# A decoder kernel: context by key halves, the first feed-forward by token halves, low parts beside the convolution on VectorE

**Trace summary.** One profiled execution on the slowest core, in us unless ns is written; L12 is line 12 of the kernel. 1 busy time (PEld: TensorE's weight loads), 2 busy tenths in 40 slices (PEclk: granted clock), 3 DMA queues, 4 the chain that ended last, 5 costly groups with the idle time before them and its releaser, 6 DMA issues.

```text
span 2408.3 us, 36414 instructions
## 1 busy us (share of the span) xinstructions
PE 2155.8 (90%) x12528; PEld 1981.5 (82%) x12528; DVE 1076.1 (45%) x1728; ACT 961.1 (40%) x1623; POOL 784.4 (33%) x576
## 2 busy tenths in 40 slices
PE   4699999999765889689999999969999999999997
PEld 3688888888654778578888888869999999999987
DVE  8465666556456278435555666555510003000032
ACT  2255655455442244334555555442222223111132
POOL 4433332233333633422333323222222222222234
PEclk9799999999777978789999999979999999999999
DMA  4355455445321100254554545311112111111123
GB/s 152 119 136 141 131 143 152 117 131 139 106 65 31 38 8 0 80 176 126 136 141 133 143 133 156 110 54 61 61 62 61 61 53 61 61 61 61 61 70 98
DMA packets 127576, 230.56 MB, mean 96 GB/s; under 512 B 40024, under 2 KB 77144, under 8 KB 127384
## 3 DMA queue, kind: packets, MB, share of 16 engines
q1 hardware_dynamic: 127512, 229.71, 33.2%
HBM read 174.12 MB, written 55.53 MB: 95 GB/s over the span
## 4 chain that ended last, share of the span: by engine, by line
PE 75%; DVE 9%; POOL 7%; issue 4%; ACT 4%; DMA 1%; SPq 1%; POOLq 0%; DVEq 0%; ACTq 0%
PE psS L310 13%; PE psS L312 13%; PE psS L311 13%; PE psO L1638 5%; PE psJ L310 4%; PE psJ L311 4%; PE psJ L312 4%; PE psS L1595 3%; POOL cT_lo L511 3%; PE psT L310 2%; PE psT L311 2%; PE psT L312 2%; PE psT L1624 2%; PE psS L1624 2%; DVE psS L1162 1%
## 5 line engine op out<-in xcount | busy, mean ns | idle before, releaser
L703 POOL TENSOR_TENSOR fw_lo<-raw,fw_hi 128x1024 fp32r<-128x1024 f32 x96 | 235.1, 2451 | 551.4 <-ACT fw_hi L968 551.4
L310 PE MATMUL psS<-hid_hi,fw_hi 128*128 128x400 f32 x1152 | 398.2, 346 | 3.4 <-DVE hid_lo L1521 2.9
L312 PE MATMUL psS<-hid_hi,fw_lo 128*128 128x400 f32 x1152 | 399.0, 346 | 0.0
L311 PE MATMUL psS<-hid_lo,fw_hi 128*128 128x400 f32 x1152 | 398.6, 346 | 0.0
L518 POOL TENSOR_TENSOR pT<-p,pT 128x600 fp32r<-128x600 f32 x112 | 165.2, 1475 | 644.2 <-ACT pT L788 644.2
L1162 DVE TENSOR_REDUCE psS<-psS 100x1 f32<-100x722 f32 x256 | 234.7, 917 | 194.9 <-PE psS L1595 194.2
L1521 DVE TENSOR_TENSOR hid_lo<-h_act,hid_hi 128x800 fp32r<-128x800 f32 x32 | 40.8, 1343 | 528.1 <-ACT hid_hi L1057 528.1
L310 PE MATMUL psJ<-cT_hi,wk_hi 128*128 128x362 f32 (+1 forms) x512 | 190.2, 371 | 65.7 <-POOL cT_lo L511 39.2
L310 PEld LDWEIGHTS psS<-hid_hi,fw_hi 128*128 128x128 f32 x1152 | 217.3, 189 | 7.0 <-DVE hid_lo L1521 4.7
L312 PEld LDWEIGHTS psS<-hid_hi,fw_lo 128*128 128x128 f32 x1152 | 218.7, 190 | 0.0
L311 PEld LDWEIGHTS psS<-hid_lo,fw_hi 128*128 128x128 f32 x1152 | 217.2, 189 | 0.0
(11 more groups left out here) (318 smaller groups left out, 4573.7 us busy)
## 6 DMA issues: line engine op xcount, KB each, us to landing
kS<-k_parts SPq DMA_DIRECT2D x384, 180.5 KB
raw<-ffn_dram SPq DMA_DIRECT2D x96, 512.0 KB, 3.5
k_parts<-kst SPq DMA_DIRECT2D x64, 362.0 KB, 3.2
k_parts<-kst SPq DMA_DIRECT2D x64, 360.0 KB, 2.8
ctx_raw<-ctxT_dram SPq DMA_DIRECT2D x32, 361.0 KB, 3.9
ctx_late<-ctxT_dram SPq DMA_DIRECT2D x28, 361.0 KB, 3.8
qS<-q_parts SPq DMA_DIRECT2D x192, 50.0 KB, 2.2
q_parts<-qst SPq DMA_DIRECT2D x16, 400.0 KB, 2.5
```

What stands on the lines that cost most here:

```text
L310: nc.tensor.matmul(out, st[0], mv_[0], start=first, stop=False)
L311: nc.tensor.matmul(out, st[0], mv_[1], start=False, stop=False)
L312: return nc.tensor.matmul(out, st[1], mv_[0], start=False, stop=last)
L703: nc.gpsimd.tensor_tensor(fw.lo[:, e, :], raw[:, e, :], fw.hi[:, e, :], ALU.subtract)\
```

**Old kernel.**

| | before |
|---|---|
| median of 3 runs | 2411.67 us (2410.17 to 2414.68) |
| the profiled execution's own time | 2410.11 us |
| its span | 2408.3 us |
| granted TensorE clock, mean | 0.927 |
| TensorE (PE) busy | 2155.8 us (90%) |
| VectorE (DVE) busy | 1076.1 us (45%) |
| ScalarE (ACT) busy | 961.1 us (40%) |
| GpSimd (POOL) busy | 784.4 us (33%) |
| share of TensorE in the chain of waits that ended last | 75% |

**Task.**

```python
def _L0_attn_ref(x, lmlg, theta, last_conv_init):   # a long convolution over the leading axis
    c = exp(-exp(lmlg)) * exp(1j * theta)
    filt = c[None, :] ** n
    conv = ifft(fft(filt) * fft(x))[:seq_len]
    return (conv + last_conv_init * filt * c).real * x

def _L0_xattn_ref(query, bank, ...):                # 16 heads of 32 channels
    q, k, v = heads(query @ Wq + bq), heads(bank @ Wk + bk), heads(bank @ Wv + bv)
    attn = softmax(q k^T / sqrt(32))
    return (attn v) @ Wo + bo

def _L0_ffn_ref(x, U1, V1, b1, U2, V2, b2):         # 512 -> 128 -> 2048 -> 128 -> 512
    return (gelu((x @ U1) @ V1 + b1) @ U2) @ V2 + b2

def _L1_attn_ref(x, Wq, Wk, Wv, Wo, gn_weight, gn_bias):
    # retention: rotary q and k, decayed scores without a softmax, a norm per head, Wo
def _L1_xattn_ref(x, y, pad_mask, Wq, Wkv, Wproj, bproj):   # as above, with masked keys
def _L1_ffn_ref(...):                                # gated, then two 2048 x 2048 layers, then back to 512

x = layernorm(x + L0_attn(x)); x = layernorm(x + L0_xattn(x, ctx)); x = layernorm(x + L0_ffn(x))
x = layernorm(x + L1_attn(x)); x = layernorm(x + L1_xattn(x, ctx, mask)); x = layernorm(x + L1_ffn(x))
```

**Modification.**

1. Attention: the context of the batches 1 to 7 of each layer is loaded, rounded and split by halves of the keys instead of by whole chunks. The second half of chunks 2 and 3 is rounded by GpSimd. The next batch's key blocks move from pairs 5, 6, 7 and the end of the batch to pairs 4, 5, 6 and 7; only pair 3 has no key block. The low part of the odd head of pair 4 moves from VectorE to GpSimd. The first batch is taken out of the loops.
2. First feed-forward: the 32 hidden units are ordered by halves of the tokens. GELU is written back to its PSUM bank; for odd units ScalarE computes it a second time as the high part. The output product, the norms and the transposes of the first four batches run beside the second half's units, and those of the last four beside the query and key products, which are ordered by halves as well and use two PSUM banks instead of four. Weight blocks of this layer are loaded earlier, three of them during the last batch of attention.
3. Convolution: the low parts of the weight blocks wk0, wv0, wq0 and of the first context, and the mask, move from GpSimd to VectorE. Two blocks of values move among the transposes.
4. Queries are computed ahead of key group 1 in both layers, and their round trip through DRAM starts ahead of that of the keys.

The diff, cut to its core:

```diff
-CONTEXT_AT = {2: (0,), 3: (1,), 4: (2, 3)}
-KEYLESS = (3, 4)
+KEYLESS = 3
 KEYS_AT = {0: (2, 1), 1: (3, 0), 2: (3, 1)}
-NEXT_KEYS_AT = {5: (0, 0), 6: (0, 1), 7: (1, 0)}
+NEXT_KEYS_AT = {4: (0, 0), 5: (0, 1), 6: (1, 0), 7: (1, 1)}
...
+
+        def tx_at(n):
+            return (bank4[2 + n % 2] if n // NB == LN_FFN0 // NB else bank4[n % 4])[:, 0:C * T]
+
...
+        h_bank = [psT[:, 0:KA], psT[:, KA:2 * KA], bank4[1], bank4[3]]
...
-        def context_part(b, c):
+        def half_part(c, i):
+            k0, kn = HALVES[i]
+            return (ctx_raw[:, c, k0:k0 + kn] if c < 2 else ctx_late[:, c, k0:k0 + kn],
...
-                wait_apart(sp, A.k_mm, 2 * C * (NB * L + b))
-                for c in range(2, C):
-                    sp.dma_start(ctx_late[:, c, :], d["ctxT"][c, :, bass.ds(b * KEYS, KEYS)])\
-                      .then_inc(A.more_in, 16)
+            def context_late(L, b, i):
+
+                k0, kn = HALVES[i]
+                wait_apart(sp, A.k_mm, 2 * C * (NB * L + b - 1) + 7 + i)
+                sp.dma_start(ctx_late[:, 2:4, k0:k0 + kn],
+                             d["ctxT"][2:4, :, bass.ds(b * KEYS + k0, kn)].rearrange("c p n -> p c n"))\
+                  .then_inc((A.late_a, A.late_b)[i], 16)
 
...
                         context(L, b + 1)
+                    elif L == 0:
+                        blocks("u1", 0, 1)
+                        blocks("v1", 0, 1)
                     keys_out(L, b, 2, 1)
                     keys_in(L, b, 4)
                     keys_out(L, b, 3, 0)
+                    if not last:
+                        context_late(L, b + 1, 0)
                     keys_in(L, b, 5)
                     if not last:
                         queries_in(L, b + 1, 0)
                     keys_out(L, b, 3, 1)
                     if not last:
-                        context_rest(L, b + 1)
+                        context_late(L, b + 1, 1)
                     keys_in(L, b, 6)
                     keys_in(L, b, 7)
+                    if last and L == 0:
+                        blocks("v1", 1, 1)
                     if not last:
                         queries_in(L, b + 1, 1)
+                        keys_out(L, b + 1, 0, 0)
...
                         keys_out(L, b + 1, 2, 0)
 
                 def first():
                     keys_in(L, 0, 0)
                     keys_in(L, 0, 1)
-                    keys_out(L, 0, 1, 0)
...
             sp.wait_ge(conv_done, C * (NB + 1))
             attention_loads(0)
-            for n, k in (("u1", 1), ("v1", 2), ("u2", 2), ("v2", 1), ("rq", 2)):
...
+                nc.gpsimd.tensor_tensor(cT.lo[:, c, :], context_part(c), cT.hi[:, c, :], ALU.subtract)\
                   .then_inc((A.ctx_even, A.ctx_odd)[c % 2], 1)
+
+            def half_lo(n, c, i):
+
+                if c >= 2 and i == 1:
+                    wait_apart(pool, A.half_own, 2 * n + c - 1)
+                else:
+                    wait_apart(pool, A.half_hi, 6 * n + 4 * i + c + 1)
+                src, hi, lo = half_part(c, i)
+                nc.gpsimd.tensor_tensor(lo, src, hi, ALU.subtract).then_inc(A.half_lo, 1)
+
+            def half_own(n, c):
+
+                wait_apart(pool, A.late_b, 16 * (n + 1))
+                src, hi, _ = half_part(c, 1)
...
                     for t in range(PAIRS):
-                        if t != 4:
-                            odd_probs_lo(L, b, t)
+                        if t == 4 and not last:
+                            half_own(b + (NB - 1) * L, 2)
+                            half_own(b + (NB - 1) * L, 3)
+                        odd_probs_lo(L, b, t)
                         if t == 1 and not first:
                             root(base + b - 1, 0)
                             shift(L, b - 1)
-                        if t == 2:
+                        if t in (2, 3) and not last:
+                            for c in (2 * t - 4, 2 * t - 3):
+                                half_lo(b + (NB - 1) * L, c, 0)
+                        if t == 4 and not last:
+                            for c in range(C):
+                                half_lo(b + (NB - 1) * L, c, 1)
+                        if t == 6:
                             add_bias(L, b, None, base + b, A.resid_done)
-                        if t in CONTEXT_AT and not last:
-                            for c in CONTEXT_AT[t]:
-                                context_lo(L, b + 1, c)
...
-            for i in range(2):
-                split_lo("wk0", i, wk)
-            for c in range(C):
-                context_lo(0, 0, c)
-            pool.wait_ge(A.mask_in, 16)
-            nc.gpsimd.tensor_scalar(maskb[:, :], mask_raw[:, :], 0.0, MASKED, ALU.is_equal, ALU.mult)\
-              .then_inc(A.mask_done, 1)
-            for i in range(2):
-                split_lo("wv0", i, wv)
-            for i in range(2):
-                split_lo("wq0", i, wqo)
...
                     act.wait_ge(A.st_mm, H * B + h + 1)
...
-                        nc.scalar.activation(dst, st_view[1], ACT.Exp, scale=SCALE).then_inc(A.exped, 1)
-
-                    if psum:
-                        high()
...
                             keys_hi(L, b + 1, *NEXT_KEYS_AT[t])
-                        if t in KEYLESS and not last:
-                            context_hi(L, b + 1, CONTEXT_AT[t][0])
-                        if t < PAIRS - 1 and t not in KEYLESS:
+                        if t == KEYLESS and not last:
+                            half_hi(L, b + 1, 2, 0)
+                        if t < PAIRS - 1 and t != KEYLESS:
                             max_rows(b, t + 1)
-                        odd_probs(b, t, psum=t == 4)
-                        if t in KEYLESS:
+                        odd_probs(b, t)
+                        if t == KEYLESS:
                             max_rows(b, t + 1)
-                        if t == 2 and not last:
-                            context_hi(L, b + 1, 0)
-                        if t == 3 and not first:
+                            if not last:
+                                half_hi(L, b + 1, 3, 0)
+                        if t in (2, 4) and not last:
+                            half_hi(L, b + 1, 0, t // 2 - 1)
+                            half_hi(L, b + 1, 1, t // 2 - 1)
...
+                    if last and L == 0:
+                        weights_hi("v2", 0, v2)
...
-                act.wait_ge(F.acc_mm, 2 * M - 1 + h)
+            def ffn0_out_hi(h):
+                act.wait_ge(F.acc_mm, M * (h + 1))
                 nc.scalar.activation(f_q.hi[:, h * HALF:(h + 1) * HALF], bank4[2 * h][:, 0:HALF], ACT.Copy)\
                   .then_inc(F.q_hi, 1)
-            for b in range(NB):
+
+            for u in range(2 * M):
+                src = h_bank[u % 4][:, 0:HALF]
+                act.wait_ge(F.h_mm, u + 1)
+                if u % 2:
+                    wait(act, F.acc_mm, u - 3)
+                    nc.scalar.activation(f_g.hi[:, u % 4, :], src, ACT.Gelu_apprx_tanh, bias=col("b1", u % M))
+                nc.scalar.activation(src, src, ACT.Gelu_apprx_tanh, bias=col("b1", u % M)).then_inc(F.h_act, 1)
+                if u in (8, 12):
+                    weights_hi("rv", u // 4 - 2, rv)
+                if u == M + 2:
+                    ffn0_out_hi(0)
+            ffn0_out_hi(1)
+            for b in range(NB // 2):
                 transposed_hi(LN_FFN0 + b, b)
...
-                        if t == 4:
-                            low_parts(b, 2 * t + 1)
...
                 for part in TWO_PI:
...
+            def weights_lo(name, i, w):
+                n = BLOCKS[name] + i
+                hi, lo, src = block_parts(name, i, w)
+                dve.wait_ge(w_hi, n + 1)
+                nc.vector.tensor_tensor(lo, src, hi, ALU.subtract).then_inc(w_split, 1)
...
+            dve.wait_ge(A.mask_in, 16)
+            nc.vector.tensor_scalar(maskb[:, :], mask_raw[:, :], 0.0, MASKED, ALU.is_equal, ALU.mult)\
+              .then_inc(A.mask_done, 1)
             dve.wait_ge(act_chain, 3)
             chain(nc.vector.tensor_tensor(taps[:, :, :], dec[:, :, :], ang[:, :, :], ALU.mult))
...
+            context_lo(0, 1)
...
                                         past[:, c, :].unsqueeze(2).to_broadcast([P, NB, T]), ALU.add)\
                   .then_inc(conv_done, 1)
+            context_lo(0, 2)
+            context_lo(0, 3)
             for k in range(1, NB):
+                if k == 3:
+                    weights_lo("wv0", 0, wv)
+                    weights_lo("wv0", 1, wv)
+                if k == 6:
+                    weights_lo("wq0", 0, wqo)
+                    weights_lo("wq0", 1, wqo)
...
+            queries_lo(0)
             for i in range(2):
                 keys_lo(0, 0, 1, i)
-            queries_lo(0)
...
+            def ffn0_norm(b):
+                dve.wait_ge(ffn0_resid, b + 1)
+                norm(LN_FFN0 + b, b, b % 2, ln_bank[b % 2][0:T, :], x_res[:, b, :])
+
+            def ffn0_apply(b):
```

(143 more changed lines are left out.)

166 lines of the change are left out of this document (87 added, 79 removed).

**Effect.** Run time went down by 1.6%.

The changed kernel takes 2373.61 us (median of 4 runs, 2368.34 to 2375.14), against 2411.99 us (median of 4 as well; the 2411.67 further up is the median of the first 3): the ratio is 0.9836, with a 95% interval of 0.9818 to 0.9854. It is faster by 38 us, where 90 were forecast.

The account below looks back on a forecast made before the run. TensorE was taken to bound most of the kernel, but not every stretch touched. Terms 42 + 20 + 25 + 5 + 4 - 6 = 90 us took 2411.67 to 2322 us, range 2280 to 2370.

Parts of the forecast that it names:

- The context by key halves: Steady attention batches: 3.0 us less in each of seven batches in each of two layers, minus 42 us.
- The scores' part: Steady attention batches: one of two keyless pairs is filled, saving half of the 2.7 us wait ahead of score matmuls.
- The strongest way to slower: Fourth and fifth pairs: late GpSimd work stalls in-order engines, 7 us per batch, half of other gains, 2485 us; slower 0.06.
- Earlier weight blocks: First feed-forward: three weight blocks, 9 us each, move into the last attention batch; 27 us, limited to about 20.
- the cap of 20 us: Last attention batch: its end limits the 27 us from three earlier weight blocks to about 20.
- The norms by token halves: Behind the first feed-forward: four of eight norms beside matmuls, four beside query and key products, minus 25 us.
- two banks and the second GELU: Rotary products with two banks instead of four, and ScalarE's second GELU: give back about 6 us.
- GpSimd away from the convolution: Convolution: moving GpSimd's splits to VectorE adds VectorE work but removes GpSimd from beside it, minus 5 us.
- Queries ahead of key group 1: Each layer: the queries' round trip through DRAM begins a few us earlier, minus 4 us.

**Why the prediction was wrong: the attention term had the wrong sign.**

The direction was right, the size was not: 90 us were forecast, 38 measured. Point by point:

- **The context by key halves: forecast -42 us, measured +17.** This is the step that failed, and the main cause of the shortfall: halves of the context were to reach TensorE earlier, and their low parts reached it later. With this part alone taken out of the changed kernel the time is 2356.6 us against 2373.6. The forecast read what TensorE waited for before (1.9 us a batch for the low part of the context, 2.7 us ahead of the scores), took the first as removed and half of the second, and charged 0.25 us for GpSimd's added work, with nothing for the place of that work in its queue. The scores' part came nearly as said, 2.7 to 1.75 us a batch. The other went the wrong way, 1.9 to 4.0 us. The key block of the second half now stands a pair earlier, in pair 5 of the eight pairs of heads. Its low parts come behind the low part of the odd head's probabilities of pair 4 in GpSimd's queue, and two of its four high parts behind those probabilities in ScalarE's. GpSimd stood idle for 2.99 us with TensorE waiting 3.73 us for the work behind.
- **That it is order and not the amount of work** is shown by moving the same instructions. With GpSimd's low parts of the second half ahead of the odd head's, and ScalarE's rounding ahead too, the kernel takes 2289.5 us, 84 us less, with the engines' work unchanged (GpSimd 24.45 us a batch against 24.37). With ScalarE's part moved alone it stays at 2374.7 us. With 1.5 us of GpSimd work taken off pair 4 instead, it takes 2361.2 us and TensorE still waits 2.73 us. That is 12.4 of the 84 us: the added work costs time too, but most of the loss is order. GpSimd's order alone was not changed in a run.
- **The clock was no term of the forecast, and it is more than half of what the halves give in the right order.** With both queues reordered the kernel takes 2289.5 us against 2356.6 without the attention part: -67 us, more than the 42 forecast. Over twelve steady batches the idle time of TensorE falls by 2.3 us a batch (4.3 to 2.0) and its busy time by 2.8 (65.4 to 62.6) for the same matmuls, with the granted clock at 1.00 instead of 0.95 to 0.96. The forecast counted idle time alone.
- **The strongest way to slower that the forecast named was this very one**, work that comes late in the fourth and fifth pairs and stalls in-order engines. It was given 7 us a batch together with the loss of half of the other gains, and so a small chance as a whole. The mechanism came true at about 1 us a batch beyond the old time, which is 4 us beyond the forecast one. A case in which the halves win nothing gives 2364 us by the forecast's own other terms, just inside its range up to 2370; a case in which they cost a little was left out.
- **Earlier weight blocks: forecast -20 us, measured -16** with the feed-forward part alone, all of it in the last batch of attention (69.4 to 53.2 us). In the whole change only 10.4 us of it are left; with the attention part taken out that batch takes 53.5 us instead of 59.0. Which of the attention part's moves costs these 5.5 us stays open; with both queues reordered the batch takes 55.8. The forecast put a block at 9 us, from six loads in 54 us. Eight blocks are issued from 628.26 to 682.17 us (u1, two of v1, two of u2, v2, two of rq), which is 7.7 us from one to the next; the cap of 20 us hid that. The 15 us between the last projection and the transposes did not shrink (14.9 and 14.6 us): ScalarE takes the second block of rq (the retention's query weights) ahead of the transposed tokens, and its load waits for a raw buffer that v2's split frees only behind the last norm.
- **The norms by token halves: forecast -25 us, and +6 for two banks and the second GELU; measured -24 together** (453.7 to 429.3 us from the last projection of layer 0 to the first of layer 1, with the feed-forward part alone). From the first product of the feed-forward to the first query product it was 88.2 us and is 60.6, -27.6, with the second GELU in it; the query and key products take 53.9 us instead of 51.9, +2.0, with two banks and four norms beside them. So the gain was sized well and its price was set too high. The profile gave the term and its size: a stretch of 43 us in which TensorE works 21 us at a clock of 0.58.
- **GpSimd away from the convolution: forecast -5 us, measured -8.2** with that part alone. VectorE took 2.66 us for an add of 128x800 beside GpSimd and 0.99 us without it. The forecast went only by the sum of busy times, and the means of one instruction had the better number: 2658 ns for 800 elements a partition beside 979 ns later in the same stage, with GpSimd idle. The page "SBUF — State Buffer" of the Trainium skill, section "Who interferes with whom", says that a VectorE instruction with two SBUF inputs contends with a GpSimd instruction that reads SBUF. The trace agrees: the inputs of these adds and those of GpSimd's subtractions beside them lie in SBUF, and an add takes 2658 ns there against 986 ns with GpSimd's work taken away.
- **Queries ahead of key group 1: forecast -4 us, measured about -9.** It was not run alone. What is left of the 56.4 us of the three other parts, when 39.2 and 8.2 are taken off, is 9 us for it and for what the parts do to one another. The traces put the same amount in its place. In the changed kernel without the attention part TensorE starts the first scores of layer 0 at 99.2 us, and at 103.5 with the convolution part alone. From the last transposes of retention to the first scores of layer 1 that kernel takes 71.3 us, and 76.0 with the feed-forward part alone.

The forecast's other parts sum to -20 - 25 - 5 - 4 + 6 = -48 us, against 56.4 measured. Their direction holds, and their sum within 8 us, in part since the queries' term and the price of the norms missed on the same side; the attention term alone moved the result out of the range.

**What to carry to other kernels.**

When work is cut finer so that it can start earlier, follow each new piece through the queue of the engine that makes it: what stands ahead of it, and for whom that waits. A wait that a profile puts down to an engine with little to do (here GpSimd, 24 us busy in 70) is first a question of order in its queue, and it may take the order of two engines to lift it. A forecast for such a change needs a middle case in which the piece arrives a little later than the whole did, and a term for the clock beside the one for the wait.

**What the runs showed of the hardware that was not expected.**

A wait of TensorE cost more than its own length here. In the kernel after, TensorE stands idle for 3.73 us up to 350.31 us, and the clock that it is granted then falls; busy time by stretch around it:

```profile
core 0: us, PE busy (x) PEld busy (x) DVE busy (x) ACT busy (x) POOL busy (x), PEclk, DMA share, GB/s
347.00:350.30 3.30, 0.00 (x0) 0.03 (x1) 0.53 (x2) 1.63 (x4) 3.30 (x4) 0.94 0.30 109
350.30:354.00 3.70, 3.69 (x17) 3.54 (x18) 0.81 (x1) 0.00 (x0) 1.68 (x2) 0.59 0.00 0
354.00:362.00 8.00, 8.00 (x68) 7.82 (x67) 6.20 (x13) 5.04 (x10) 1.49 (x1) 1.00 0.30 87
```

At 0.59 most of that stretch runs at 1.2 GHz; a matmul of 128x360 takes 0.50 us in it and 0.33 us at the full 2.4 GHz. Without the wait no steady batch of the reordered kernel leaves the full clock, and TensorE's busy time falls by 2.2 us a batch for the same matmuls. Of the 84 us that the reordering gave, about 14 x 2.2 = 31 us are clock, an estimate from the steady batches. The page "TensorE: Matmul & The Clock Gate" of the Trainium skill, section "What's actually happening", has the clock at one of two levels, by how busy the engine was. The trace agrees: 0.59 behind the idle time, 1.00 from 354 us on.

The kernel before paid for the clock as well, with shorter waits. Six steady batches of layer 0, in the kernel before, in the kernel after and with both queues reordered, in the same columns:

```profile
185.99:604.30 418.31, 392.72 (x2522) 347.63 (x2520) 252.43 (x426) 228.64 (x408) 128.53 (x114) 0.96 0.50 136
```

```profile
174.76:598.00 423.24, 388.81 (x2522) 344.82 (x2520) 248.77 (x420) 225.95 (x420) 146.24 (x156) 0.96 0.50 135
```

```profile
169.63:557.17 387.54, 375.43 (x2521) 332.61 (x2520) 248.76 (x420) 226.09 (x420) 146.65 (x156) 1.00 0.55 147
```

In the kernel before the clock fell to 1.2 GHz once in each of these batches, though no wait of TensorE in them was longer than 1.9 us. At 212.7 us, for one, it fell behind three waits of 0.5, 0.9 and 0.5 us ahead of score matmuls. With both queues reordered, the longest wait in these batches is 0.75 us and TensorE is idle for 2.0 us in 64.6, and the clock did not fall. Which of the earlier kernel's short waits brought its clock down is not shown.
